# A two-phase graph and attention kernel: the loops over pairs of graphs written out

**Profile.** The page is one execution under the profiler, slowest core; times in us unless marked ns, Lnnn a source line. Parts: engine busy times, 40 slices in busy tenths (PEclk is TensorE's granted clock), DMA queues, the critical chain, the costliest instruction groups (busy, mean ns, idle before and its releaser), DMA issues.

```text
span 1695.6 us, 53128 instructions
## 1 busy us (share of the span) xinstructions
PE 1506.8 (89%) x16642; PEld 1292.2 (76%) x16642; DVE 1317.2 (78%) x4145; ACT 1225.8 (72%) x3569; POOL 1079.0 (64%) x1259
## 2 busy tenths in 40 slices
PE   4999999956898899998999888999989999999885
PEld 3888888846777787887788777778778788787774
DVE  5555555555888888888888888888888888888884
ACT  4555555515787888888878788887788888888874
POOL 3333433324666777777777777777667777777764
PEclk9999999977999999999999999999999999999998
DMA  5444444324787667777767677776766777776765
GB/s 182 141 146 145 136 136 136 124 75 82 140 152 147 143 147 154 155 161 157 151 145 151 146 148 156 154 154 142 152 145 142 154 152 161 160 158 144 152 115 112
DMA packets 599202, 243.98 MB, mean 144 GB/s; under 512 B 545906, under 2 KB 562290, under 8 KB 599154
## 3 DMA queue, kind: packets, MB, share of 16 engines
q1 hardware_dynamic: 599154, 243.38, 63.0%
HBM read 75.52 MB, written 33.55 MB: 64 GB/s over the span
## 4 chain that ended last, share of the span: by engine, by line
PE 18%; POOL 18%; issue 14%; ACT 11%; SPq 8%; DMA 5%; DVE 3%; POOLq 1%; ACTq 0%; DVEq 0%
POOL prob L846 9%; SPq L773 7%; PE ps_g L1105 6%; ACT prob L918 5%; DMA pt<-prob 5%; PE ps_o L1156 5%; POOL ot L851 3%; ACT prob L926 2%; PE ps_g L1179 2%; POOL out_t L817 2%; PE ps_g L1123 2%; POOL v L835 2%; POOL bias L807 2%; PE ps_g L1092 1%; ACT h2t L890 1%
## 5 line engine op out<-in xcount | busy, mean ns | idle before, releaser
L846 POOL TENSOR_TENSOR prob<-prob 128x512 f16<-128x512 f32 x512 | 599.6, 1188 | 238.1 <-ACT prob L926 229.1
L918 ACT ACTIVATE prob<-a,least 128x256 f32<-128x256 f32 x1024 | 511.0, 505 | 79.2 <-POOL prob L846 55.1
L1006 DVE CUSTOM_DVE_ANT_0 a<-ps_s,bias 128x256 f32<-128x256 f32 x1024 | 377.6, 418 | 38.6 <-PE ps_s L1137 38.1
L1105 PE MATMUL ps_g<-h2t,attn_hi 128*128 128x256 f32 x2048 | 350.0, 295 | 0.6 <-DVE h2t L980 0.6
L926 ACT ACTIVATE prob<-prob 128x512 f16<-128x512 f32 x512 | 310.5, 624 | 48.3 <-DMA pt<-prob 48.3
L1014 DVE TENSOR_REDUCE nonzero<-a 128x2 f32<-128x512 f32 x512 | 334.6, 680 | 2.9 <-issue 1.8
L1105 PEld LDWEIGHTS ps_g<-h2t,attn_hi 128*128 128x128 f32 x2048 | 298.8, 200 | 3.8 <-DVE h2t L980 1.0
L1156 PE MATMUL ps_o<-pt,v 128*32 128x256 f16 x6144 | 188.0, 276 | 32.5 <-DMA pt<-prob 32.5
L1105 PE MATMUL ps_g<-h2t,attn_lo 128*128 128x256 f32 x1024 | 213.7, 292 | 0.0
L918 ACT ACTIVATION_READ_ACCUMULATOR prob<-a,least 128x1 f32 x1024 | 198.4, 194 | 2.6 <-issue 2.6
L1156 PEld LDWEIGHTS ps_o<-pt,v 128*32 128x32 bf16 x6144 | 158.8, 98 | 52.1 <-issue 39.7
(11 more groups left out here) (108 smaller groups left out, 2553.1 us busy)
## 6 DMA issues: line engine op xcount, KB each, us to landing
x_in<-in_x SPq DMA_DIRECT2D x32, 512.0 KB, 4.3
out_t_scratch<-out_t SPq DMA_DIRECT2D x32, 512.0 KB, 3.0
h<-in_x SPq DMA_DIRECT2D x32, 512.0 KB, 5.1
out_t<-out_t_scratch SPq DMA_DIRECT2D x32, 512.0 KB, 4.2
out<-result SPq DMA_DIRECT2D x64, 256.0 KB, 2.3
adj_t_in<-in_adj_t SPq DMA_DIRECT2D x32, 256.0 KB, 3.2
adj_in<-in_adj SPq DMA_DIRECT2D x32, 256.0 KB, 5.2
pt<-prob SPq DMA_TRANSPOSE x512, 3.2
```

Of the source, the lines that this page charges most:

```text
L846: pool.tensor_tensor(prob16[:, h % 4, 1], prob[:, h % PROBS], prob16[:, h % 4, 0], ALU.subtract).then_inc(p_lo_ready, 1)
L918: op = act.activation(prob[:, h % PROBS, t], a[:, h % AS, t], ACT.Exp, bias=least[:, h % AS, t:t + 1], scale=-1.0, accum_out=row_sum[:, u, ...
L1006: op = dve.tensor_tensor_reduce(a[:, h % AS, t], ps_s[:, h % QUAD, t], bias[:, u, t], -1.0, BIG, ALU.add, ALU.min, least[:, h % AS, t:t + 1])
L1105: op = pe.matmul(ps_g[:, QK_BANK[t], w * N:(w + 1) * N], (attn_hi, attn_lo)[s][:, w * KT + k, t * P:(t + 1) * P], h2t[:, m, k], start=((s, ...
```

**Timings so far.**

| what | us |
|---|---|
| median of three runs | 1703.66 |
| the profiled execution, its own time | 1697.39 |
| its span in the trace | 1695.6 |
| TensorE matmuls busy | 1506.8 (89%) |
| VectorE busy | 1317.2 (78%) |
| ScalarE busy | 1225.8 (72%) |
| GpSimd busy | 1079.0 (64%) |
| TensorE busy from 60.00 to 95.00, in phase one | 34.95 of 35.00 |

**Task.**

```python
h = relu(layernorm(x))                                  # [32, 256, 512]
top1 = argmax(h.mean(1) @ router_w + router_b)          # one of 4 experts per graph
out = adj @ (h @ expert_w[top1])
x = x + relu(batchnorm_per_expert(out))                 # moments over all graphs of an expert
h = relu(layernorm(x))
q, k, v = heads(h @ Wq.T), heads(h @ Wk.T), heads(h @ Wv.T)   # 16 heads of 32
a = q @ k.T * 512 ** -0.5 + (adj + adj)
p = softmax(where(row_nonzero, a, -inf))                # rows of zeros give zeros
x = x + merge(p @ v) @ Wo.T
```

**Modification.** In both phases every engine's `hinted` loop becomes a Python loop, so that all sixteen pairs are written out. `i` is then a Python integer in every pair: wait values and the addresses that depend on the graph are constants. The order of the work, the tiles and the waits are the same.

```diff
-                with hinted(sp, 1, PAIRS - 2) as i:
+                for i in range(1, PAIRS - 2):
                     pair(i, False)
...
-                with hinted(pool, 1, PAIRS - 1) as i:
+                for i in range(1, PAIRS - 1):
                     pair(i, False)
...
-                with hinted(act, 1, PAIRS - 1) as i:
+                for i in range(1, PAIRS - 1):
                     pair(i, False)
...
-                with hinted(dve, 1, PAIRS - 1) as i:
+                for i in range(1, PAIRS - 1):
                     pair(i, False)
...
-                with hinted(pe, 1, PAIRS - 1) as i:
+                for i in range(1, PAIRS - 1):
                     pair(i, False)
...
         frame(None, None, (0, 0), None)
         pair(0, False)
-        with hinted(eng, 1, PAIRS - 1) as i:
+        for i in range(1, PAIRS - 1):
             pair(i, False)
         pair(PAIRS - 1, True)
```

**Predicted.** Phase two was taken as bound by the chain from engine to engine, no engine being full. The forecast added 4 us, counted of the 7 us that written-out frames suggested: 1703.7 + 4 = 1708 us, range 1690 to 1726 with 8 chances in 10.

**Effect.** The kernel now needs 0.61% more time.

| | before | after |
|---|---|---|
| median of seven runs, us | 1700.88 (1698.09 to 1704.51) | 1712.03 (1708.29 to 1717.34) |
| ratio of after to before | | 1.0061, 95% interval 1.0043 to 1.0079 |
| the profiled execution, its own time, us | 1697.39 | 1708.29 |
| its span, us | 1695.6 | 1706.5 |
| waits for a transpose, ScalarE + TensorE, us | 48.3 + 32.5 | 56.3 + 41.2 |

The kernel became 0.61% slower. The page of the kernel after: the head, the slices of the DMA engines, the DMA queues (packets, MB, share of sixteen engines), and the chain of work that ended last by engine.

A forecast was written before the change was run, and what follows sets the result against it.

The forecast's parts named there:

- Phase one gives nothing: Phase one: TensorE is busy 34.95 of 35 us, so register arithmetic before a wait is hidden; 0 us gained.
- Register arithmetic is worth some 8 us: Phase two: constants save some 0.1 us a step, perhaps three steps on a frame's chain, 0.3 us, 8 us over 28 frames.
- The written-out frames of the old trace show what all frames will cost: Phase two: the first pair's frames averaged 40.19 us against 39.94 looped; 0.25 us more for each of 28 frames, 7 us.
- the discount: Phase two: the first pair also carries the start of the pipeline, so only 4 of the 7 us are counted.
- Instructions arrive late at the engine that runs them: Last written-out pair: ScalarE's 2.61 us standing was taken for late instructions, which a loop body on the chip does not suffer.
- The strongest way to the other side: Phase two: instructions in time, slow first frames only the start, 0.3 us a frame gained, 1695 us; faster by over 0.2%: 0.31.

**Why the prediction was right, and where a step of it failed.**

The main cause of the outcome: writing out TensorE's program makes the chip fetch it anew for every pair of graphs (134 packets of 16 KB and not 25), over DMA engines that from 400 us on were already at a share of 0.71 before the change (0.78 after). The float16 transposes then land later (a median of 4.59 us and not 3.22 when a 16 KB packet of TensorE's instructions passes), and ScalarE and TensorE wait for them. With all programs but TensorE's written out the kernel took 1687.29 us, 0.79% less than before; with TensorE's as well, as in the change, 1712.03 us, 0.61% more. A kernel in which nothing was written out, and only TensorE's loop body was made two pairs long so that it was fetched anew each turn, took 1728.60 us, 1.84% more. So the change is a sum of two: some 13 us gained by the programs of the other engines, some 24 us lost by TensorE's.

The forecast was 1708 us, 4 us more than before; measured were 1712.03, 11 us more than the 1700.88 of before. It was right in its sign and near in its size, and the nearness is in part luck, as below.

- **Phase one gives nothing.** Near enough: TensorE was busy there for 34.95 of 35 us in the middle, and phase two started 1.0 us later than before.
- **Register arithmetic is worth some 8 us.** It was priced at 0.1 us for each of three transposes on the chain of a frame (a frame is what an engine does for one graph in phase two). Of the 1.46 us from one issue to the next, 1.23 were read as the issue; the row that starts the step has 1.28. The difference of 0.10 us between the steps stands all the same. With SyncE's program alone written out the kernel was 0.46% faster, 8 us; with those of ScalarE, VectorE and GpSimd alone it did not move; with all four together it was 12.7 us faster, so the term was too small. Beside a written-out TensorE SyncE's part was worth 1.2% (ratio to before 1.0174 with TensorE alone, 1.0055 with both), which no term of the prediction held.
- **The written-out frames of the old trace show what all frames will cost.** This was the step that carried the forecast. They were 0.25 us longer than loop frames, and the changed kernel's frames are 0.38 us longer (40.32 against 39.94), 10.3 us over 27 of them. The mis-sized term is the discount: of 7 us only 4 were counted, on the ground that the first pair holds the start of the pipeline. Nothing needed to be taken off. But that 0.25 us came close is partly luck: it was the mean of two frames, 40.60 and 39.77 us, where loop frames alone range from 39.27 to 41.79, and the same two frames, written out in both kernels, took 40.76 and 40.36 us after the change.
- **Instructions arrive late at the engine that runs them.** This step failed. The 2.61 us for which ScalarE stood in the last pair were taken as the price of streaming. The waits of the kernel before have one such row,

```profile
ACT prob L918 <- issue: 2.6, 1, 2.6
```

  and the kernel after, with ScalarE streaming throughout, has none for that line. In the trace of before the gap comes after ScalarE has left its loop. All five kernels in which ScalarE kept its loop have such a row, of 0.8 to 2.6 us; of the three in which it was written out one has a row, of 0.2 us. With ScalarE, VectorE and GpSimd written out together the time did not move (ratio 1.0000). TensorE did not wait for its own instructions either: with its program alone written out it was idle for 13.4 us more than before, and its waits for transposes alone grew by 17.7 us. The price of streaming is paid by somebody else's transfers, to which the DMA shares of the written-out frames (0.76 and 0.84 against 0.72 in a loop frame), quoted in the prediction, pointed.
- **The strongest way to the other side: instructions arrive in time and the gain comes in full, 1695 us.** It exists as a kernel: with TensorE left in its loop and the rest written out the time was 1687.29 us.

The Trainium skill, "Runtime: NRT & Kernel Launch", section "Instruction fetch mechanics", says that TensorE keeps 128 KiB, 2048 instructions, and that the sequencer refills it in 16 KiB blocks over a DMA queue of its own. The trace agrees: queue 8's packets are 16 KB, a pair of frames has some 1,830 matmuls and weight loads in the profile's rows, and a body of one pair left queue 8 at 25 packets where a body of two took 123. The packets of queue 14, with the other engines' instructions, are 8 KB here. The same section has the boundary cost "mostly hidden" and prefers full unrolling. For the engine that fetches, these runs agree; for the kernel they do not, as the written-out TensorE program cost 1.74% by itself.

**What to carry to other kernels.**

Instruction fetches are DMA traffic: before a long loop is written out, or its body lengthened, look at the instruction rows of the DMA queues and at how busy the DMA engines are where a transfer is waited for. Choose engine by engine: here the short program whose issue sits on the chain (SyncE) gained by being written out, and the long one (TensorE) had to stay a loop with a body that is fetched once. A profile that has written-out and looped stretches of the same work side by side hints at the price of unrolling before it is done; two such frames, as here, are too few to size it.

**What was not expected of the hardware.**

- A lower clock beside a loss need not be its cause: the kernel with TensorE's loop body two pairs long took 1728.60 us in a run with a mean granted clock of 0.978 and 1727.31 in one with 0.959.
- 109 more packets of 16 KB in 1.7 ms, 1.8 MB beside 243 MB of data, cost 29 us when TensorE alone was written out: some 0.27 us for each packet (an estimate, 29 / 109), a quarter of the 1.14 us that such a packet lasts there.
- Packets of 8 KB for the other engines (78 more) did not move the time, although the 76 transposes in the changed kernel's trace that met one of them alone between issue and landing took 3.83 us in the median and not 3.22.
- With constant addresses a store's issue on SyncE is longer, a median of 0.51 us and not 0.36 (0.51 too with SyncE alone written out), and the kernel with SyncE alone written out is faster all the same:

```profile
L778 SPq DMA_DIRECT2D out<-result x64: 332/362/1451, 456.2 to 1693.1; - x64
```

```profile
L778 SPq DMA_DIRECT2D out<-result x64: 332/512/1933, 458.6 to 1704.0; - x64
```

The first of these is the kernel before, the second the kernel after (shortest, median and longest ns, first and last start).
